# Attention outputs of a token encoder: keys' sums beside V's channels, gathered by a DMA instead of transposed on TensorE

**Profile.** The page is one execution under the profiler, slowest core; times in us unless marked ns, Lnnn a source line. Parts: engine busy times, 40 slices in busy tenths (PEclk is TensorE's granted clock), DMA queues, the critical chain, the costliest instruction groups (busy, mean ns, idle before and its releaser), DMA issues.

```text
span 1805.4 us, 50736 instructions
## 1 busy us (share of the span) xinstructions
PE 1693.1 (94%) x14070; PEld 1296.7 (72%) x14070; DVE 1404.8 (78%) x5150; ACT 1130.5 (63%) x2665; POOL 759.6 (42%) x586
## 2 busy tenths in 40 slices
PE   3789999999999999999999999999999999999995
PEld 2457777777777777777777777777777777777765
DVE  5887788887888878788888878888878888787742
ACT  1366666666666666667666666666666666666661
POOL 4124544344454434445434445443434544344322
PEclk9599999999999999999999999999999999999997
DMA  4221222222122222212222212222221222222110
GB/s 118 61 87 58 84 87 87 83 75 87 55 83 86 89 80 77 79 61 87 82 88 75 83 63 78 87 85 84 76 87 55 83 86 88 80 75 72 60 40 15
DMA packets 169074, 138.42 MB, mean 77 GB/s; under 512 B 29673, under 2 KB 160283, under 8 KB 169019
## 3 DMA queue, kind: packets, MB, share of 16 engines
q1 hardware_dynamic: 169040, 138.00, 24.1%
HBM read 22.73 MB, written 10.91 MB: 19 GB/s over the span
## 4 chain that ended last, share of the span: by engine, by line
PE 60%; SPq 12%; issue 10%; DVE 8%; DMA 4%; ACT 4%; POOL 1%; DVEq 1%; ACTq 0%; POOLq 0%
PE bank L1055 28%; PE slot L1006 16%; SPq L404 11%; PE bank L1027 10%; DMA q_aug<-max_rows 3%; PE slot L1008 3%; DVE slot L795 2%; PE bank L1065 2%; ACT probsT L628 1%; PE bank L1038 1%; DVE xT_low L787 1%; ACT xT_high L596 1%; DVE qk_parts L907 1%; DVE row_max L795 1%; PE bank L1047 1%
## 5 line engine op out<-in xcount | busy, mean ns | idle before, releaser
L795 DVE CUSTOM_DVE_ANT_0 slot<-slot,dist 128x333 f32<-128x333 f32 (+1 forms) x1536 | 734.6, 528 | 86.3 <-PE slot L1006 72.1
L628 ACT ACTIVATE probsT<-slot 128x333 f32<-128x333 f32 (+1 forms) x1536 | 584.2, 444 | 260.0 <-PE slot L1008 255.2
L1006 PE MATMUL slot<-k_aug,q_aug 96*128 96x333 bf16 (+1 forms) x1536 | 354.1, 312 | 24.0 <-DMA k_aug<-qk_parts 22.8
L1006 PE MATMUL slot<-q_aug,k_aug 108*128 108x333 bf16 (+1 forms) x1536 | 348.5, 308 | 12.7 <-DMA q_aug<-max_rows 9.4
L497 POOL TENSOR_TENSOR act_T_low<-relu_T,act_T_high 128x666 fp32r<-128x666 f32 x128 | 206.9, 1616 | 186.5 <-ACT relu_T L666 98.1
L1027 PE MATMUL bank<-probsT,v_sb 128*32 128x333 f32 (+1 forms) x3072 | 242.2, 447 | 0.3 <-DVE x L871 0.3
L541 POOL TENSOR_TENSOR x<-x,h_mid 128x768 f32<-128x768 f32 x32 | 58.5, 1828 | 387.1 <-DVE x L871 387.1
L795 DVE DVE_READ_ACCUMULATOR2_ANT row_max<- 128x1 f32 (+1 forms) x1536 | 211.9, 138 | 0.0
L1008 PEld LDWEIGHTS slot<-diagonal,ident_bf 128*128 128x128 bf16 (+1 forms) x1536 | 161.0, 105 | 61.0
L1006 PEld LDWEIGHTS slot<-q_aug,k_aug 108*128 108x128 bf16 (+1 forms) x1536 | 142.5, 105 | 83.3 <-issue 33.9
L1008 PE MATMUL slot<-diagonal,ident_bf 128*128 128x128 bf16 (+1 forms) x1536 | 202.1, 212 | 0.0
(11 more groups left out here) (125 smaller groups left out, 3327.6 us busy)
## 6 DMA issues: line engine op xcount, KB each, us to landing
q_aug<-qk_parts SPq DMA_DIRECT2D x768, 41.6 KB, 2.2
k_aug<-qk_parts SPq DMA_DIRECT2D x768, 41.6 KB, 2.2
v_sb<-v_next SPq DMA_DIRECT2D x32, 768.0 KB, 4.1
h_old<-h_bias SPq DMA_DIRECT2D x32, 384.0 KB, 2.7
imgA<-x_dram SPq DMA_DIRECT2D x32, 256.0 KB, 3.9
out_dram<-x SPq DMA_DIRECT2D x32, 256.0 KB
imgB<-x_dram SPq DMA_DIRECT2D x32, 128.0 KB, 3.7
imgB<-x_dram SPq DMA_DIRECT2D x32, 112.0 KB, 2.8
```

What stands on the lines that cost most here:

```text
L628: last = act.activation(probsT[0:rows(t), h % RING, t, :], slot[k][0:rows(t), i, 0:S], ACT.Exp, scale=slope(h))
L795: last = dve.tensor_tensor_reduce(slot[k][0:rows(t), i, 0:S], slot[k][0:rows(t), i, 0:S], dist[0:rows(t), (2 - t) * P:(2 - t) * P + S], 1. ...
L1006: last = pe.matmul(slot[k][0:rows(t), i, 0:S], lhs, rhs, start=True, stop=(what == "max"))
```

**Timings so far.**

| what | value |
| --- | --- |
| time, median of 3 (lowest to highest) | 1802.57 us (1800.52 to 1803.7) |
| the profiled execution's own time | 1807.19 us |
| its span | 1805.4 us |
| granted TensorE clock, mean | 0.982 of full speed |
| TensorE matmul (PE) busy | 1693.1 us, 94% |
| VectorE (DVE) busy | 1404.8 us, 78% |
| ScalarE (ACT) busy | 1130.5 us, 63% |
| GpSimd (POOL) busy | 759.6 us, 42% |
| one iteration, 906 to 960 us (54 us): PE, DVE, ACT busy | 52.55, 43.72, 35.59 us |
| DVE busy in the 6 us from 948, around otok1 | 5.51 us |
| chain that ended last, by engine | PE 60%, SPq 12%, issue 10%, DVE 8%, DMA 4%, ACT 4% |

**Reference program.**

```python
qkv = x @ W_qkv.T + b_qkv
qkv = qkv.reshape(B, S, 3, H, Hd).transpose(2, 0, 3, 1, 4)
q, k, v = (qkv[0], qkv[1], qkv[2])
scores = jnp.einsum('bhqd,bhkd->bhqk', q, k) / math.sqrt(Hd)
...
bias = -slopes[:, None, None] * rel
probs = jax.nn.softmax(scores + bias[None], axis=-1)
out = jnp.einsum('bhqk,bhkd->bhqd', probs, v)
out = out.transpose(0, 2, 1, 3).reshape(B, S, D)
return out @ W_out.T + b_out
```

**Modification.** V's 32 columns of a head become channel, one, channel, one, and so on, so the even rows of a head's "pv" are outputs and the odd rows are their sums. ScalarE copies the bank to one half of a doubled oT, as before. A DMA of SyncE then moves the 128 rows of one group of four heads to 64 partitions with two rows each: o_sums[:, 0] holds outputs of a channel and o_sums[:, 1] the sums. For each 128 channels (two groups) VectorE takes a reciprocal of 128 x 333 sums and multiplies ("*divide"), ScalarE writes the high part ("*high_output") and VectorE the low part ("*low_output") from SBUF. The transposes otok and ont and their uses of the banks are gone. The banks of all other fills are the same.

```diff
--- before.py
+++ after.py
@@ -50,32 +50,32 @@
 
 ORDER = {
     0: [0, "pv3", "xt0", 1, "xt1", 2, "mt1", "low_bv"],
-    1: [0, 1, "otok3", "y2", 2],
-    2: [0, 1, "ont1", "qk0", 2],
+    1: [0, 1, "*divide1", "y2", 2],
+    2: [0, 1, "*high_output1", "*low_output1", "qk0", 2],
     3: [0, 1, "proj0", "*scales1", "*tern0", "*split", 2],
     4: [0, 1, "*wo", "qk1", "proj1", "*high0", "mt2", "low01", 2, "*norm2"],
     5: [0, "*middle0", "pv0", 1, 2],
-    6: [0, "qk2", "*normalize2", "qk3", "*tern2", "otok0", 1, "*tern1", 2],
+    6: [0, "qk2", "*normalize2", "qk3", "*tern2", 1, "*tern1", 2],
     7: [0, "v01", 1, "x2t0", 2, "*split", "*high1", "low23", "x2t1"],
     8: [0, "low45", "*edges", 1, 2, "*tern3", "pv1", "ffn0", "mt3"],
     9: [0, 1, 2, "*middle1", "ffn1"],
-    10: [0, 1, "ffn2", "low67", "otok1", "w1t0", 2, "*square0", "w1t1", "ffn3"],
+    10: [0, 1, "ffn2", "low67", "*divide0", "w1t0", 2, "*square0", "w1t1", "ffn3"],
     11: [0, "*square2", 1, "v2", "ffn4", "*round2", 2, "ffn5", "*scales2", "*proj0", "*square4", "ffn6", "*split",
         "w1t2"],
     12: [0, 1, 2, "ffn7", "scale2", "*square6"],
     13: [0, "mt0", 1, "*round6", 2, "*proj1", "w1t3", "*norm1", "pv2", "w2t0"],
-    14: [0, 1, 2, "ont0", "w2t1", "y0"],
-    15: [0, 1, 2, "*split", "y1", "w2t2", "otok2", "w2t3", "*normalize1"],
+    14: [0, 1, 2, "*high_output0", "*low_output0", "w2t1", "y0"],
+    15: [0, 1, 2, "*split", "y1", "w2t2", "w2t3", "*normalize1"],
 }
-PART_OF = dict(xt="next", mt="own", qk="next", v="next", pv="own", otok="own", ont="own", proj="prev", x2t="prev",
+PART_OF = dict(xt="next", mt="own", qk="next", v="next", pv="own", proj="prev", x2t="prev",
                ffn="prev", y="prev")
 ROUNDED = {"*round2": 2, "*round6": 6}
 PREPARE = ["*scales1", "*tern0", "*tern1", "*tern2", "*tern3", "*wo", "*scales2", "*proj0", "*proj1"]
 SQUARES = {"*square0": 0, "*square2": 2, "*square4": 4, "*square6": 6}
-PART_OF.update(pv3="prev", otok3="prev", ont1="prev", mt0="next", y2="late")
+PART_OF.update(pv3="prev", mt0="next", y2="late")
 BANK_OF = {name: k for k, names in enumerate((
-    "xt0 otok3 mt1 ont1 qk1 proj0 mt2 qk3 x2t0 ffn1 pv1 mt3 otok1 v2 ffn5 ffn7 pv2 otok2 y0 low_bv low01 low45 low67 w1t2 scale2 w1t3 w2t2".split(),
-    "pv3 y2 xt1 qk0 proj1 qk2 pv0 otok0 v01 x2t1 ffn0 ffn2 ffn3 ffn4 ffn6 ont0 mt0 y1 low23 w1t0 w1t1 w2t0 w2t1 w2t3".split(),
+    "xt0 mt1 qk1 proj0 mt2 qk3 x2t0 ffn1 pv1 mt3 v2 ffn5 ffn7 pv2 y0 low_bv low01 low45 low67 w1t2 scale2 w1t3 w2t2".split(),
+    "pv3 y2 xt1 qk0 proj1 qk2 pv0 v01 x2t1 ffn0 ffn2 ffn3 ffn4 ffn6 mt0 y1 low23 w1t0 w1t1 w2t0 w2t1 w2t3".split(),
 )) for name in names}
 PART_OF.update(low_bv="weights", low="weights", w1t="weights", scale="weights", w2t="weights")
 
@@ -222,9 +222,8 @@
         v_sb = sb("v_sb", [P, NT, H, 32])
         v_next = sb("v_next", [P, NT, H, 32])
         probsT = sb("probsT", [P, RING, NT, S])
-        oT = sb("oT", [P, SP3])
-        recip = sb("recip", [P, NT, 4])
-        o_norm = sb("o_norm", [P, NT, D])
+        oT = sb("oT", [P, 2, S])
+        o_sums = sb("o_sums", [P, 2, S])
 
         o_normT = pair("o_normT", [P, NC, SP3])
         h_mid = sb("h_mid", [P, NT, D])
@@ -249,7 +248,7 @@
         wo_raw = flat[:, NC * 3 * D:NC * 4 * D].rearrange("p (c n) -> p c n", c=NC)
         old_flat = h_old[:, :, :].rearrange("p t d -> p (t d)")
         steps_i = old_flat[:, 0:BW].bitcast(I32)
-        steps_f = o_norm[:, :, :].rearrange("p t d -> p (t d)")[:, 0:BW]
+        steps_f = xn[:, :, :].rearrange("p t d -> p (t d)")[:, 0:BW]
 
         relu_flat = relu_T[:, :, :].rearrange("p a b -> p (a b)")
         ternary_rows = relu_flat[:, 0:HID]
@@ -309,7 +308,10 @@
         aug_loaded = [sem(f"aug_loaded{g}") for g in range(GROUPS)]
         max_step = sem("max_step")
         max_loaded = [sem(f"max_loaded{g}") for g in range(GROUPS)]
+        o_loaded = sem("o_loaded")
         recip_ready = sem("recip_ready")
+        o_divided = sem("o_divided")
+        o_normT_ready = sem("o_normT_ready")
 
         o_normT_high = sem("o_normT_high")
         x2T_high = sem("x2T_high")
@@ -409,8 +411,17 @@
                 sp.dma_start(q_aug[KLIN:KMAX, 4 * g:4 * g + 4, :],
                              max_rows[:, g % 2, :]).then_inc(max_loaded[g], 16)
 
+            def load_outputs(g, it, n):
+
+                step_taken(sp, f"pv{g}", it)
+                if not isinstance(n, int) or n or g > 1:
+                    wait_alone(sp, o_normT_ready, n * NC + g // 2)
+                sp.dma_start(o_sums[64 * (g % 2):64 * (g % 2) + 64, :, :], oT[:, g % 2, :]).then_inc(o_loaded, 16)
+
             def body(it):
                 nxt = it + 1
+                if has("prev", it):
+                    load_outputs(3, it, it - 1)
                 if has("own", it):
                     load_max("mt1", 1, it)
                     step_taken(sp, "v2", it, back=1)
@@ -418,11 +429,9 @@
                         take_wait(sp, "pv3", it)
                     sp.dma_start(v_sb[:, :, :, :], v_next[:, :, :, :]).then_inc(v_loaded, 16)
                 if has("load", it):
-
                     wait_alone(sp, tokens_ready, it + 2)
                     load_images(it + 2)
                 if has("late", it):
-
                     wait_alone(sp, y_summed, it - 1)
                     sp.dma_start(out[it - 2, 0:2 * P, :].rearrange("(t p) d -> p t d", p=P),
                                  y_sb[:, 0:2, :]).then_inc(stored, 16)
@@ -435,7 +444,7 @@
                         load_aug(0, part)
                 if has("own", it):
                     load_max("mt2", 2, it)
-
+                    load_outputs(0, it, it)
                     wait_alone(sp, h_bias_ready, it + 1)
                     if has("prev", it):
                         step_taken(sp, "proj1", it)
@@ -446,12 +455,12 @@
                     for part in range(3):
                         load_aug(1, part)
                 if has("load", it):
-
                     wait_alone(sp, xn_ready, it + 2)
                     wait_alone(sp, h_bias_ready, it + 2)
                     load_text(it + 2)
                 if has("own", it):
                     load_max("mt3", 3, it)
+                    load_outputs(1, it, it)
                 if has("next", it):
                     if has("own", it):
                         scores_done(sp, it, 2)
@@ -459,6 +468,9 @@
                         wait_alone(sp, ready, 2 * nxt + 2)
                         load_aug(2, part)
                     load_max("mt0", 0, it)
+                if has("own", it):
+                    load_outputs(2, it, it)
+                if has("next", it):
                     if has("own", it):
                         scores_done(sp, it, 3)
                     for part in range(3):
@@ -603,18 +615,22 @@
             def take_maxima(name, it, g):
                 take(name, it, max_rows[:, g % 2, :], rows_=12)
 
-            def take_pv(g, it):
+            def take_pv(g, it, n):
 
                 name = f"pv{g}"
                 take_wait(act, name, it)
 
-                before = f"otok{(g - 1) % 4}"
-                if g == 3:
-                    take_wait(act, before, it, back=1)
-                elif has("prev", it) or g:
-                    take_wait(act, before, it)
+                if not isinstance(n, int) or n or g > 1:
+                    wait_alone(act, o_loaded, (n * GROUPS + g - 1) * 16)
                 k = BANK_OF[name]
-                act.activation(oT[:, 0:S], bank[k][:, 0:S], ACT.Copy).then_inc(drained[k], 1)
+                act.activation(oT[:, g % 2, :], bank[k][:, 0:S], ACT.Copy).then_inc(drained[k], 1)
+
+            def high_output(n, c, it):
+
+                wait_alone(act, o_divided, n * NC + c + 1)
+                if c == 0 and has("prev", it):
+                    step_taken(act, "proj1", it)
+                act.activation(o_normT[0][:, c, 0:S], o_sums[:, 0, :], ACT.Copy).then_inc(o_normT_high, 1)
 
             def abs_edges(n):
                 wait_alone(act, edges_ready, n + 1)
@@ -632,7 +648,7 @@
             def take_general(name, it):
                 kind, n = kind_of(name)
                 if kind == "pv":
-                    take_pv(n, it)
+                    take_pv(n, it, it - 1 if n == 3 else it)
                 if kind == "mt":
                     take_maxima(name, it, n)
                 if kind == "w1t":
@@ -644,8 +660,6 @@
                     take(name, it, w2T[:, 2 * n:2 * n + 2, :].rearrange("p m d -> p (m d)"))
                 if kind == "xt":
                     take_high(name, it, xT[0][:, n, :], xT_high)
-                if kind == "ont":
-                    take_high(name, it, o_normT[0][:, n, :], o_normT_high)
                 if kind == "x2t":
                     take_high(name, it, x2T[0][:, n, :], x2T_high)
                 if kind == "qk":
@@ -688,6 +702,10 @@
 
                             wait_alone(act, stored, it * 32)
                             normalize(1, x2, h_mid, it - 1, x2_ready)
```

(67 more changed lines are left out.)

**Outcome.** Change in run time: +26.8%.

| what | before | changed |
| --- | --- | --- |
| time, median | 1803.13 us | 2285.74 us (2282.48 to 2289.37) |
| ratio to before | 1 | 1.2679 (95% interval 1.2654 to 1.2704) |
| period of one iteration in the loop | 53.0 us | 68.3 us |
| granted TensorE clock, mean | 0.982 | 0.890 |

A forecast was written before the change was run, and what follows sets the result against it. The prediction took TensorE, busy 94% of the span where the change acts, to set the pace: 1802.6 - 75 (transposes) + 22 (new TensorE waits) + 16 (q and k loads) = 1766 us, range 1725 to 1815.

The forecast's parts named there:

- The place of the DMAs in the queue: SyncE's output DMAs: issues of 0.59 us, placed beside the q and k loads, not ahead of the most urgent ones.
- the way to the other side: Lumps and DMA wait stall maxima, banks and projection by 3 us an iteration, 96 us: about 1824 us; slower had chance 0.18.
- The flight: Output DMA between oT and the division: about 2.2 us.
- The reciprocal's price: VectorE's division: 333 elements estimated at about 2.1 us, or 0.5 us at the rate of the other forms.
- VectorE's lumps: Two 2.5 us blocks of reciprocal and product on VectorE, charged 0.7 us of new TensorE waits an iteration, 22 us.
- the 5.51 of 6 us busy around step 10: VectorE's load where one lump falls, already 5.51 of 6 us before the change.
- 1735 us for a cheap reciprocal: Whole kernel: if the reciprocal is cheap, the time is near 1735 us.
- The 75 us saved on TensorE: Removing 576 transposes takes 75 us off TensorE's path, chosen between 63 us by chain and 95.3 us by busy time.
- not 95: Busy time of the 576 removed transposes on TensorE: 63.7 + 31.6 = 95.3 us.
- The chain through the loads of q and k: 12 issues and a landing, of fixed length, hold back savings beside them: 0.5 us an iteration, 16 us.

**Why the prediction was wrong.**

**The outcome.** The forecast was about 2% faster; the kernel became 26.8% slower (1.2679, interval 1.2654 to 1.2704). The main cause is the place of the output DMAs in SyncE's program order. With these DMAs issued by ScalarE instead, the kernel took 2004 us instead of 2286; with them left on SyncE, but two of the four put 8 and 6 issues further forward among the q and k loads, it took 1997 us. Of 483 us lost, 282 are this. The second cause is the long reciprocal on VectorE, some 142 us.

**The place of the DMAs in the queue** is the step that failed. The prediction said of them that "they lie beside the q and k loads, not ahead of the most urgent ones", and charged 16 us for what these loads hold back. It asked what the new DMAs would delay, and not what would delay them. In a queue that issues in order, at 0.64 us an issue, the output of the second group of heads stood behind 24 loads of q and k parts and that of the fourth behind 12. In one iteration the second group's output was complete in SBUF at 1118.6 us, seven of the 24 and two other loads were still to be issued, and its DMA was issued at 1125.0; that of the fourth was complete at 1153.6 and issued at 1156.8. VectorE also walks its program in order and stood idle at the divisions, 249 us in all, 7.8 us an iteration, with the maxima, the ReLU and the drain of y2 behind it. TensorE then had nothing to fill, q and k of the next sample came later, and their loads moved back too: the queue's share of the chain grew from 12% to 34%. The stall was foreseen in kind, as the way to the other side, but at 3 us an iteration and 1824 us in all; the period grew by 15.3 us. The flight was mis-sized too, 2.2 us taken from a smaller load where this DMA took 3.1 us, but that is the small part: with no output DMA at all the kernel took 1966 us, 38 us less than with ScalarE issuing them.

**What the stalls did to the clock** was not in the sum. After 6 us in which TensorE was busy for 2.98, the granted clock had means of 0.68 and 0.75 in the next two stretches of 6 us, part of each at 1.2 GHz; over the span it was 0.890 instead of 0.982. TensorE's busy time was 1808 us with the output DMAs on SyncE's queue and 1703 us with them on ScalarE's, for the same matmuls, so up to 105 of the 282 us are matmuls at the lower clock (0.890 against 0.960). This is a bound: no run held the clock and moved the DMAs.

**The reciprocal's price was right, its weight was not.** It was estimated at 2.1 us from one of 12 elements and took 2.24 us. The Trainium skill, on its page "VectorE: DVE Perf Modes", section "First, the fixed hardware budget", says that this operation divides iteratively, with a repeat count of 8. If each repeat took one cycle of the 0.96 GHz that this page of the Trainium skill gives under "Specifications", 333 elements would take an estimated 2.8 us. The trace shows 2.24 us against 0.33 us for a copy, so it agrees in kind, and the measured size decides. But the forecast charged 0.7 us an iteration of waits, 22 us, for VectorE's lumps. With the reciprocal replaced by a copy the kernel took 146 us less, and 142 us less when the output DMAs were on ScalarE's queue. Two reciprocals of this size, whose results nothing uses, put at the same places in the kernel before cost 105 us, 3.3 us an iteration. VectorE's 78% was read as room; the 5.51 of 6 us busy around step 10, which the prediction quotes, was the number that counted, and the fills behind the lump are drained in order. (The forecast's 1735 us for a cheap reciprocal is not its own sum either: 1766 without the 22 is 1744.)

**The 75 us saved on TensorE never came.** With the output DMAs and the large reciprocals both out (the gathering and the division left out), the kernel still took 1826 us, 1.3% over before. TensorE's busy time in it is 1654.5 us, 39 us under the 1693.1 before, not 95 and not the 75 that the forecast took, and its idle time was 57 us longer, so nothing was left of the saving. That the transposes' modelled busy time overlapped that of their neighbours would fit the 39, but was not tested. The chain through the loads of q and k, with 12 issues and a landing, which the forecast charged with 16 us, stayed: SyncE's queue has 12% of the chain as before, and TensorE waited 28.5 us for k_aug where it was 22.8. But there were also waits that the transposes had covered (for the squares of GpSimd 30 times instead of 2, 14.9 us instead of 4.0), and waits for VectorE's operations with two inputs in SBUF, which fell together with GpSimd's: 12.9 us instead of 1.8 for the low part of the outputs, 13.9 instead of 1.9 for the parts of the maxima. The forecast had put both at nothing. How the last 23 us divide among these is open.

**The sum as measured**, each edit on top of the one before, from the changed kernel's 2286 us down: output DMAs issued by ScalarE -282 us (2004 us), reciprocal as a copy -142 us (1861 us), no output DMA and no issue -35 us (1826 us), and 23 us that remain to the kernel before: 483 us with rounding, against a forecast of 37 us to the other side.

**What to carry to other kernels.**

Before work is handed to a DMA, write down the issuing engine's program from the moment its data is ready to the moment its consumer stands in line, and count the issues between, at the price of one from the trace; an engine that consumes in order can turn each of those microseconds into a stall of all that is queued behind. Price a long instruction on a helper engine by the stretch where it falls and by whose drains wait behind it, not by the engine's share over the span. Do not take a transfer's share of the chain for what its removal gives: here some 160 us of flight gave back 38. And work of a bottleneck engine that only fills a wait for something else is worth nothing when it is taken away: look at what the next instruction would wait for without it.

**What the runs showed of the hardware.**

- In these traces a reciprocal of 128 x 333 float32 in SBUF takes 2.24 us on VectorE, a copy of the same 0.33 us and a product 0.51 us. From 12 elements (0.228 us, read from PSUM) the slope is (2.238 - 0.228) / 321 = 6.3 ns an element.
- VectorE's operations with two inputs in SBUF were held up while GpSimd ran one: the low part, 0.50 us undisturbed, had a mean of 1.02 us and a maximum of 2.03 us in the changed kernel, and with no output DMA and a copy for the reciprocal a difference of 12 elements took 1.05 us instead of 0.17 us at the start of a GpSimd subtraction. In the changed kernel one low part began at 1164.06 us, took 1.56 us and ended 0.37 us after a GpSimd sum of 1163.44 to 1165.25. In the kernel before, the low parts read from PSUM took at most 0.56 us. The Trainium skill states this on the page "SBUF — State Buffer", section "SBUF: two separate sides": VectorE and GpSimd share a pair of ports under an exclusive lock, which a VectorE instruction with two SBUF inputs contends for with a GpSimd one that reads SBUF, and the one that starts first has it for its whole length. The traces agree with it, with these numbers.
- A DMA from 128 partitions of SBUF to 64 others, 166.5 KB, took 3.1 us from issue to landing when SyncE issued it and 3.6 us when ScalarE did; a load of q or k parts of 41.6 KB took 2.2 us.
